# Running the first two row blocks of a graph layer jointly, with x and x2 kept in places of their own and prepared by a plan of turns

## The chip, the cores and the metric

One core of a Trainium2 chip runs the whole kernel, in float32 data with the matmuls in the `fp32r` form (a float32 value is split into a rounded high part and the rest, and three matmuls stand for one exact product). The metric is the device time of one execution in microseconds (us), lower is better. The engines are TensorE (PE), VectorE (DVE), ScalarE (ACT), GpSimd (POOL) and SyncE (SP, which here only issues DMAs). Each runs its own instructions strictly in order and waits on semaphores for the others.

## What is computed

```python
# x: [4096, 128], adj: [4096, 4096], x2: [4096, 128]
def _cxin_conv(x, a, eps, W, b):
    ax = a @ x
    h = ax + (1.0 + eps[0]) * ax
    for i in range(3):
        h = relu(h @ W[i].T + b[i])
    return h
# layer 1: both convolutions use the same adj
out1 = _cxin_conv(layernorm(x), adj, eps1, W1, b1)
out2 = _cxin_conv(x2,           adj, eps2, W2, b2)
x = x + concatenate((out1, out2), axis=1) @ Wm.T + bm
# layer 2: top-2 of 8 experts over layernorm(x), hidden 512, relu
x = x + mixture_of_experts(layernorm(x))
```

The two products `adj @ layernorm(x)` and `adj @ x2` are most of the work, and the change lies in how they begin.

## The kernel before

**Tiling.** The 4096 result rows are eight *blocks* of 512. For one block the 4096 inner elements are 32 k-tiles of 128, one per *turn*. A turn takes one 128x512 tile of adj, and TensorE does six matmuls with it: three (`Xh` with `Ah`, `Xh` with `Al`, `Xl` with `Ah`) for the half that belongs to `layernorm(x)` and three for the half of `x2`. They accumulate in two PSUM banks: `up0`, `up1` for even blocks, `acc0`, `acc1` for odd ones. The list `sums = [upP, acc]` names the two pairs.

**adj.** SP loads adj in chunks of 512 KB (two turns) into a ring of four, `raw`. ACT copies each tile to its high part `Ah` (`adj_high`), DVE subtracts to get the low part `Al` (`adj_low`), both in rings of four tiles. The split for turn t+3 is written at turn t, and `adj_high` of turn k waits until TensorE is done with turn k-4 (`gnn_done`), since it takes that tile's place.

**x and x2.** `Xh` and `Xl` hold all 32 k-tiles of both halves for the whole kernel. They are made during block 0 only, in eight *groups* of 512 rows, q = 0 to 7, four k-tiles each: SP loads a group of x into `th` and one of x2 into `rawx2` (two places each, so group q waits for group q-2), DVE takes the mean and variance (`variance`: 4 statistics and 7 small operations), ACT the square root, DVE the reciprocal with a correction step (5 small operations) and the scaling of four 128x128 tiles in `th` (`normalise`), ACT copies to `Xh`, and POOL subtracts for `Xl` (`x2_low`, `x_low`; DVE does it for x of group 0). In block 0, turns 4q-6 to 4q-4 do group q (`x_parts`), and TensorE waits before turn 4q for `x_lo` and `x2_lo` of q.

**Chain.** In the turns of block b, the layers of block b-1 run between the adj turns, one *stage* at a time by the table `CHAIN` (h0, three layers, merge, rows, norm, gates, top, rank), ending with POOL scattering rows to the experts' lists. Block 7 is followed by the experts' tiles. Each engine has a function `body` that walks `plan(b)`: stages, then `adj_high` or `adj_low`, and in block 0 the preparation of x. In block 0 there is no chain.

Names that the change touches: `plan`, `x_parts`, `SPLIT_W`, `load_x`, `load_adj`, `x2_low`, `x_low`, `gnn`, `adj_high`, `x_high`, `adj_low`, `variance`, `normalise`, `x_prepare`. Lines of before used below: L801 is DVE's low part of any tile (helper `low`), L674 ACT's high part of any tile (helper `high`), L539 to L541 the three matmuls (helper `three`), L470 and L475 POOL's low parts of x2 and x, L812 to L825 the variance, L832 to L840 the inverse root, L843 the scaling, L704 stage h0 of the chain, with which ACT takes a finished block out of PSUM.

Of the kernel before, what the change touches and what calls it, by code (L numbers as in the profile page):

```python
# [98 lines left out]
SPLIT_W = 26  # L99
X_AHEAD = 6  # L100


# [1045 lines left out]
```

## Time and profile before

| | |
|---|---|
| time, median of 3 | 656.0 us (655.56 to 660.65) |
| the profiled execution | 654.69 us, span 652.6 us |
| TensorE busy | 590.7 us, 91% of the span |
| VectorE busy | 397.1 us, 61% |
| ScalarE busy | 378.7 us, 58% |
| GpSimd busy | 199.7 us, 31% |
| granted TensorE clock, mean | 0.986 |
| HBM traffic | 190 GB/s over the span |

The page cuts the span into 40 slices of 16.3 us and prints the busy share of each in tenths:

```profile
PE   3776799999999998999999999999999969999980
...
DVE  6887857556755655665576577666456644344462
```

Read the first five digits of each row against the rest: there TensorE is at 3 to 7 tenths and DVE at 6 to 8, in all later slices TensorE is at nearly all. These first slices are block 0.

### The profile page before, as it was taken

The page shows a single profiled execution, that of the slowest core. Times are in us where ns is not written, and L with a number is a line of the kernel's source. Part 1 is how long each engine was busy: PE and PEld are TensorE (multiplying, and loading weights), DVE is VectorE, ACT ScalarE, POOL GpSimd, SP SyncE. Part 2 cuts the span into 40 slices and gives each one's busy share as a digit, 9 for nine tenths or more (in the row PEclk, how much of TensorE's full clock was granted, in tenths as well). Part 3 has the DMA queues.
Part 4 walks back from the last instruction along what each step waited for, and adds up shares of the span by engine and source line. Part 5 has one row for each costly group of instructions (what it writes and reads, how often), then busy time and mean ns, then how long its engine had stood idle before and what let it go on. Part 6 is the DMA issues. An engine that isn't in the chain of part 4 may idle for free.

```text
span 652.6 us, 9865 instructions
## 1 busy us (share of the span) xinstructions
PE 590.7 (91%) x2896; PEld 478.9 (73%) x2896; DVE 397.1 (61%) x1095; ACT 378.7 (58%) x724; POOL 199.7 (31%) x210
## 2 busy tenths in 40 slices
PE   3776799999999998999999999999999969999980
PEld 3444587788788786878878877787888868889870
DVE  6887857556755655665576577666456644344462
ACT  4334475566546546656664755665597738577660
POOL 3332511230150141024015012301535475545552
PEclk9899999999999999999999999999999989999996
DMA  7545354564474555356456475646758648876894
GB/s 290 174 144 174 138 191 135 183 204 160 150 207 154 176 172 176 134 172 210 161 177 177 163 219 162 213 142 208 232 168 255 192 127 245 260 245 216 261 307 145
DMA packets 46064, 124.29 MB, mean 190 GB/s; under 512 B 7136, under 2 KB 13024, under 8 KB 46016
## 3 DMA queue, kind: packets, MB, share of 16 engines
q1 hardware_dynamic: 41184, 113.84, 55.0%
q0 software_dynamic: 4544, 9.38, 3.9%
q8 instruction: 19, 0.31, 0.2%
q10 hardware_dynamic: 288, 0.52, 0.2%
q14 instruction: 29, 0.24, 0.1%
HBM read 106.02 MB, written 17.69 MB: 190 GB/s over the span
## 4 chain that ended last, share of the span: by engine, by line
PE 61%; DVE 15%; DMA 9%; issue 6%; ACT 4%; POOL 3%; SPq 0%; POOLq 0%; DVEq 0%; ACTq 0%
PE acc L539 8%; PE acc L540 8%; PE acc L541 8%; PE up L539 7%; PE up L540 7%; PE up L541 7%; DVE Al L801 4%; PE ty L629 4%; DMA results<-tyr,xr 4%; PE lay L539 3%; PE lay L541 3%; PE lay L540 2%; DMA wbuf<-wraw 2%; DMA xr<-slots 2%; POOL results L502 2%
## 5 line engine op out<-in xcount | busy, mean ns | idle before, releaser
L801 DVE TENSOR_TENSOR Al<-raw,Ah 128x512 fp32r<-128x512 f32 x256 | 181.3, 728 | 75.5 <-ACT Ah L674 73.9
L674 ACT ACTIVATE Ah<-raw 128x512 fp32r<-128x512 f32 x256 | 157.3, 631 | 89.0 <-PE acc L541 46.9
L539 PE MATMUL up<-Ah,Xh 128*128 128x512 f32 x256 | 106.3, 415 | 28.7 <-DVE Al L801 15.9
L502 POOL DMA_INDIRECT results<-tyr,xr x78 | 79.6, 1021 | 81.1 <-DVE tyr L1040 68.0
L539 PE MATMUL acc<-Ah,Xh 128*128 128x512 f32 x256 | 102.7, 401 | 0.0
L540 PE MATMUL up<-Al,Xh 128*128 128x512 f32 x256 | 102.2, 399 | 0.0
L541 PE MATMUL up<-Ah,Xl 128*128 128x512 f32 x256 | 102.0, 398 | 0.0
L494 POOL DMA_INDIRECT slots<-rowsrc,slots x64 | 69.3, 1083 | 105.5 <-DVE slots L934 83.9
L540 PE MATMUL acc<-Al,Xh 128*128 128x512 f32 x256 | 101.1, 395 | 0.0
L541 PE MATMUL acc<-Ah,Xl 128*128 128x512 f32 x256 | 101.1, 395 | 0.0
L539 PEld LDWEIGHTS up<-Ah,Xh 128*128 128x128 f32 x256 | 48.8, 190 | 49.7 <-DVE Al L801 21.1
L629 PE MATMUL ty<-th,wbuf 128*128 128x256 f32 x312 | 73.7, 379 | 0.0
L483 POOL COPY rowsrc<-rowsrc 128x512 f32<-128x512 f32 x8 | 11.9, 1486 | 201.0 <-DVE rowsrc L843 201.0
L801 DVE TENSOR_TENSOR ll<-hbuf,lh 128x512 fp32r<-128x512 f32 x48 | 33.2, 692 | 56.0 <-ACT lh L712 56.0
L746 ACT ACTIVATE th<-up,wbuf 128x256 f32<-128x256 f32 x156 | 61.6, 488 | 2.5 <-PE up L541 2.5
L629 PEld LDWEIGHTS ty<-th,wbuf 128*128 128x128 f32 x312 | 56.4, 190 | 6.1
L541 PEld LDWEIGHTS up<-Ah,Xl 128*128 128x128 f32 x256 | 48.7, 190 | 12.0
L541 PEld LDWEIGHTS acc<-Ah,Xl 128*128 128x128 f32 x256 | 48.0, 187 | 11.7
L540 PEld LDWEIGHTS up<-Al,Xh 128*128 128x128 f32 x256 | 49.0, 191 | 10.1
L539 PEld LDWEIGHTS acc<-Ah,Xh 128*128 128x128 f32 x256 | 48.0, 188 | 11.3
L540 PEld LDWEIGHTS acc<-Al,Xh 128*128 128x128 f32 x256 | 48.1, 188 | 10.9
L711 ACT ACTIVATE hbuf<-lay,smallS 128x512 f32<-128x512 f32 x48 | 33.9, 706 | 32.0 <-PE lay L541 32.0
(168 smaller groups left out, 866.9 us busy)
## 6 DMA issues: line engine op xcount, KB each, us to landing
raw<-adj_l SPq DMA_DIRECT2D x128, 512.0 KB, 3.6
wbuf<-wraw SPq DMA_DIRECT2D x39, 516.0 KB, 4.0
xr<-slots SPq DMA_DIRECT2D x39, 130.0 KB, 2.9
yin<-results SPq DMA_DIRECT2D x14, 256.0 KB, 4.8
slots<-empty SPq DMA_DIRECT2D x8, 390.0 KB, 4.6
th<-x_rows SPq DMA_DIRECT2D x8, 256.0 KB, 2.7
rawx<-x_rows SPq DMA_DIRECT2D x8, 256.0 KB, 3.0
xres<-x_rows SPq DMA_DIRECT2D x8, 256.0 KB, 4.1
```

Of the source, the lines that this page charges most:

```text
L483: nc.gpsimd.tensor_copy(rowsrc[1][:, :, 0:D], rowsrc[0][:, :, 0:D]).then_inc(rows_made, 1)
L494: pool.indirect_dma_start(out=slot_rows[:, :], in_=rowsrc[p // JT][:, p % JT, :], in_offset=None, out_offset=bass.IndirectOffsetOnAxis(ap= ...
L502: pool.indirect_dma_start(out=result_rows[:, :], in_=tyr[:, i % YR, a * D:a * D + D], in_offset=None, out_offset=bass.IndirectOffsetOnAxis ...
L539: pe.matmul(ps, wh, ih, start=start, stop=False)
L540: pe.matmul(ps, wh, il, start=False, stop=False)
L541: return pe.matmul(ps, wl, ih, start=False, stop=stop)
L629: last = pe.matmul(ty[:, 0:TS], wbuf[:, i % WR, HID + c * P:HID + c * P + P], th[:, i % 2 * 2 + c // 2, at], start=c == 0, stop=c == HC - 1)
L674: return nc.scalar.activation(dst, src, ACT.Copy)
L711: nc.scalar.activation(hbuf[:, half, :], lay[half][:, :], ACT.Relu, bias=bias)
L746: last = nc.scalar.activation(th[:, i % 2 * 2 + pair, at], upP[pair][:, at], ACT.Relu, bias=wbuf[:, i % WR, WS + c:WS + c + 1])
L801: return nc.vector.tensor_tensor(dst, src, f(hi), ALU.subtract)
```

## The change

The first two blocks share one sequence of turns. `JOINT` lists chunks as (block, chunk): the first twenty chunks (40 turns) hold all 16 of block 0 and four of block 1, which use the k-tiles of `Xh` and `Xl` that exist by then; the last twelve chunks (24 turns) are the rest of block 1. The chain of block 0 runs in those 24 turns (`FIRST_CHAIN`), in place of 32. x and x2 get places for all eight groups (`xraw`, `x2raw`), so their loads wait for nothing. The preparation is a table of steps by turn (`X_STEPS`); statistics and inverse of groups 2 and 3, 4 and 5, 6 and 7 are done in one pass, and the scaling moves from DVE to ACT, as four activations with scale and bias. In the first four turns TensorE does all x2 halves before the x halves.

```diff
-SPLIT_W = 26
-X_AHEAD = 6
+SPLIT_W = (30, 33)
+FIRST_CHAIN = {0: ["h0"], 2: ["layer1"], 4: ["layer2"], 7: ["layer3"], 10: ["merge"], 12: ["rows"], 13: ["norm_a"],
+               14: ["norm_b"], 16: ["normT"], 18: ["gates"], 20: ["top_a"], 21: ["top_b"], 23: ["rank"]}
+JOINT = [(0, 0), (0, 1), (1, 0), (0, 2), (0, 3), (1, 1), (0, 4), (0, 5), (0, 6), (0, 7), (1, 2), (0, 8), (0, 9),
+         (0, 10), (0, 11), (1, 3), (0, 12), (0, 13), (0, 14), (0, 15)] + [(1, c) for c in range(4, NC)]
+FIRST_TURNS = KC * 20
+X_LOADS = {2: 2, 4: 3, 5: 4, 6: 5, 8: 6, 9: 7}
+GROUPS = [(0,), (1,), (2, 3), (4, 5), (6, 7)]
+X_STEPS = {0: [(SQUARE, 1), (HIGH2, 1), (ROOT, 1)], 1: [(SCALE, 1), (HIGH2, 2)], 2: [(NORM, 1)], 3: [(HIGH, 1)],
+           4: [(SQUARE, 2), (HIGH2, 3)], 5: [(SQUARE, 3)], 6: [(ROOT, 2)], 7: [(SCALE, 2)], 8: [(NORM, 2)], 9: [(HIGH, 2)],
...
+           26: [(NORM, 7), (HIGH2, 7)], 28: [(HIGH, 7)]}
 def plan(b):
...
+    if b == 0:
+        return [(s, [s + AHEAD], [], None) for s in range(FIRST_TURNS)]
+    if b == 1:
+        return [(s, [s + AHEAD], FIRST_CHAIN.get(s - FIRST_TURNS, []), None) for s in range(FIRST_TURNS, 2 * KT)]
...
             def load_x(q):
-                if q >= 2:
-                    sp.wait_ge(x_lo, q - 1)
-                    sp.wait_ge(x2_lo, q - 1)
-                sp.dma_start(th[:, q % 2, :], x[q]).then_inc(x_in[q % 2], 16)
-                sp.dma_start(rawx2[:, q % 2, :], x2[q]).then_inc(x2_in[q % 2], 16)
+                sp.dma_start(xraw[:, q, :], x[q]).then_inc(x_in[q], 16)
+                sp.dma_start(x2raw[:, q, :], x2[q]).then_inc(x2_in[q], 16)
...
+            def gnn_first(s):
+                if s == 0:
+                    pe.wait_ge(x2_lo, 1)
+                    for r in range(JT):
+                        pe.wait_ge(adj_lo, r + 1)
+                        three(sums[0][1][:, :], Xh[:, r, D:2 * D], Xl[:, r, D:2 * D], Ah[:, r % RING, :],
+                              Al[:, r % RING, :], r == 0, False)
+                    pe.wait_ge(x_lo, 1)
+                three(sums[0][0][:, :], Xh[:, s, 0:D], Xl[:, s, 0:D], Ah[:, s % RING, :], Al[:, s % RING, :], s == 0, False)\
+                    .then_inc(gnn_done, 1)
...
+                elif step == NORM:
+                    u = [q in g for g in GROUPS].index(True)
+                    act.wait_ge(ln_done, u + 1)
+                    for t in range(JT):
+                        to = xraw[:, q, t * D:t * D + D]
+                        at = GROUPS[u].index(q) * JT + t
+                        last = nc.scalar.activation(to, to, ACT.Identity, bias=nrm[:, 6, at:at + 1],
+                                                    scale=nrm[:, 5, at:at + 1])
+                    last.then_inc(x_normed, 1)
...
+                elif step == SCALE:
+                    n = JT * len(GROUPS[q])
+                    inverse(q, n)
+                    nc.vector.scalar_tensor_tensor(out=nrm[:, 6, 0:n], in0=mean[:, 0:n], scalar=-1.0, in1=nrm[:, 5, 0:n],
+                                                   op0=ALU.mult, op1=ALU.mult).then_inc(ln_done, 1)
```

SQUARE is the statistics (and, for the last member of a pass, the variance) on DVE; ROOT the square root on ACT; SCALE the inverse on DVE with one more small operation, the bias; NORM the scaling on ACT; HIGH and HIGH2 the high parts of x and x2 on ACT, each followed on POOL by its low part. At a turn each engine first splits adj for turn t+3 and then does its part of the steps listed. TensorE waits for the low parts of group q before the first turn that uses it: turns 6, 12, 16, 22, 26, 32 and 36 for q = 1 to 7.

How the rows of the engines move. ACT first: one group in the middle of block 0 before (`Xh<-rawx` is the high part of x2, `Xh<-th` that of x, `nrm<-nrm` the square root):

```order
L674 ACTIVATE Xh<-rawx 128x4x128 [waits x2_in1]
L691 ACTIVATE nrm<-nrm 128x4 [waits ln_step]
L674 ACTIVATE Ah<-raw 128x512 [waits gnn_done,raw_in1] x2
L674 ACTIVATE Xh<-th 128x4x128 [waits ln_done]
L674 ACTIVATE Ah<-raw 128x512 [waits gnn_done,raw_in2] x2
```

ACT in turns 5 to 10 of the changed kernel, where groups 2 and 3 are under way:

```order
L744 ACTIVATE Ah<-raw 128x512 [waits gnn_done,raw_in0] x2
L765 ACTIVATE nrm<-nrm 128x8 [waits ln_step]
L744 ACTIVATE Ah<-raw 128x512 [waits gnn_done,raw_in1] x2
L772 ACTIVATE xraw<-xraw,nrm 128x128 [waits ln_done]
L772 ACTIVATE xraw<-xraw,nrm 128x128 x3
L744 ACTIVATE Ah<-raw 128x512 [waits gnn_done,raw_in2]
L744 ACTIVATE Xh<-xraw 128x4x128 [waits x_normed]
L744 ACTIVATE Ah<-raw 128x512 [waits gnn_done,raw_in2]
L772 ACTIVATE xraw<-xraw,nrm 128x128 [waits ln_done]
L772 ACTIVATE xraw<-xraw,nrm 128x128 x3
```

The square root now serves two groups, one or two adj tiles stand between a wait for DVE and the next, and four scalings per group are new on ACT. DVE before, from the inverse root of one group to the statistics of the next (`Al<-raw,Ah` is `adj_low`):

```order
L832 RECIPROCAL nrm<-nrm 128x4 [waits sd_done]
L834 TENSOR_TENSOR nrm<-nrm 128x4 [waits ln_step]
L836 TENSOR_TENSOR nrm<-nrm 128x4 [waits ln_step]
L838 TENSOR_SCALAR nrm<-nrm 128x4 [waits ln_step]
L840 TENSOR_TENSOR nrm<-nrm 128x4 [waits ln_step]
L843 TENSOR_SCALAR th<-th,mean,nrm 128x128 [waits ln_rstd]
L843 TENSOR_SCALAR th<-th,mean,nrm 128x128 x3
L801 TENSOR_TENSOR Al<-raw,Ah 128x512 [waits adj_hi] x3
L812 BN_STATS stats<-th 128x6 [waits x_in1]
```

The same place of the changed kernel (turns 7 to 11):

```order
L921 RECIPROCAL nrm<-nrm 128x8 [waits sd_done]
L923 TENSOR_TENSOR nrm<-nrm 128x8 [waits ln_step]
L925 TENSOR_TENSOR nrm<-nrm 128x8 [waits ln_step]
L927 TENSOR_SCALAR nrm<-nrm 128x8 [waits ln_step]
L931 TENSOR_TENSOR nrm<-nrm 128x8 [waits x_normed,ln_step]
L953 SCALAR_TENSOR_TENSOR nrm<-mean,nrm 128x8 [waits ln_rstd]
L887 TENSOR_TENSOR Al<-raw,Ah 128x512 [waits adj_hi] x3
L897 BN_STATS stats<-xraw 128x6 [waits x_in4]
L897 BN_STATS stats<-xraw 128x6 x3
```

The four scalings are gone from DVE, and the small operations work on eight columns for two groups; the adj tiles stand as before.

## Rows read from the trace of the kernel before

**Rows 1.** Busy time of the engines by stretch, with granted clock, DMA share and GB/s.
```profile
core 0: us, PE busy (x) PEld busy (x) DVE busy (x) ACT busy (x) POOL busy (x), PEclk, DMA share, GB/s
5.00:10.00 5.00, 0.02 (x1) 0.05 (x1) 4.39 (x13) 2.72 (x6) 1.01 (x1) 1.00 1.00 371
...
20.05:29.00 8.95, 8.54 (x28) 6.34 (x29) 7.29 (x19) 3.44 (x7) 3.86 (x3) 0.81 0.56 187
29.50:39.00 9.50, 6.62 (x25) 4.19 (x24) 7.81 (x25) 3.44 (x7) 2.73 (x2) 1.00 0.49 165
82.00:136.50 54.50, 54.41 (x247) 43.51 (x246) 33.96 (x90) 31.29 (x53) 12.22 (x14) 1.00 0.54 174
```

**Rows 2.** What TensorE waited for in 0 to 82 us: total, times, longest.
```profile
PE up L539 <- DVE Al L801: 15.3, 17, 1.5
PE up L539 <- DVE Xl L801: 10.0, 1, 10.0
PE up L539 <- POOL Xl L475: 2.8, 1, 2.8
```

**Rows 3.** Timeline of ACT, stage h0 of blocks 0 and 1: start, duration, instruction.
```profile
81.41 1.39 ACT L704 ACTIVATE lh<-up,eps1p 128x512 fp32r<-128x512 f32 x2
135.94 1.33 ACT L704 ACTIVATE lh<-acc,eps1p 128x512 fp32r<-128x512 f32 x2
```

**Rows 4.** Timeline of TensorE, start of turn 4 of block 0.
```profile
20.05 0.80 PE L539 MATMUL up<-Ah,Xh 128*128 128x512 f32 x1 [2.79 <-POOL Xl L475]
...
21.07 0.63 PE L541 MATMUL up<-Ah,Xl 128*128 128x512 f32 x1
21.50 0.63 PE L539 MATMUL up<-Ah,Xh 128*128 128x512 f32 x1
...
24.02 0.40 PE L540 MATMUL up<-Al,Xh 128*128 128x512 f32 x1
...
25.42 0.40 PE L540 MATMUL up<-Al,Xh 128*128 128x512 f32 x1
```

**Rows 5.** Timeline of DVE in the middle of block 0, one group of x.
```profile
26.56 3.08 DVE L801 TENSOR_TENSOR Al<-raw,Ah 128x512 fp32r<-128x512 f32 x2 [0.62 <-ACT Ah L674]
29.57 0.86 DVE L812 BATCH_NORM_STATS2 stats<-th 128x6 f32<-128x128 f32 x4
...
32.11 0.69 DVE L801 TENSOR_TENSOR Al<-raw,Ah 128x512 fp32r<-128x512 f32 x1 [0.79 <-ACT Ah L674]
32.72 0.17 DVE L832 RECIPROCAL nrm<-nrm 128x4 f32<-128x4 f32 x1
...
33.72 1.12 DVE L843 TENSOR_SCALAR th<-th,mean,nrm 128x128 f32<-128x128 f32 x4
```

**Rows 6.** Timeline of POOL in the same stretch.
```profile
26.09 1.30 POOL L475 TENSOR_TENSOR Xl<-th,Xh 128x512 fp32r<-128x512 f32 x1 [4.83 <-ACT Xh L674]
27.65 1.45 POOL L470 TENSOR_TENSOR Xl<-rawx,Xh 128x512 fp32r<-128x512 f32 x1 [0.26 <-ACT Xh L674]
```

**Rows 7.** Timeline of ACT at the start and at the weights' split.
```profile
6.24 1.13 ACT L674 ACTIVATE Ah<-raw 128x512 fp32r<-128x512 f32 x2
...
74.40 0.19 ACT L674 ACTIVATE wgh<-wgS 128x8 fp32r<-128x8 f32 x1
74.50 1.04 ACT L674 ACTIVATE Wsh<-stage_w 128x1024 fp32r<-128x1024 f32 x1
```

**Rows 8.** Timeline of DVE at the start, group 0 of x.
```profile
4.86 1.17 DVE L825 SCALAR_TENSOR_TENSOR nrm<-mom 128x4 f32<-128x4 f32 x1
6.37 0.18 DVE L832 RECIPROCAL nrm<-nrm 128x4 f32<-128x4 f32 x1 [0.34 <-ACT nrm L691]
...
7.37 1.11 DVE L843 TENSOR_SCALAR th<-th,mean,nrm 128x128 f32<-128x128 f32 x4
...
9.79 1.29 DVE L801 TENSOR_TENSOR Al<-raw,Ah 128x512 fp32r<-128x512 f32 x2
```

**Rows 9.** The page's groups of instructions: a biased activation of 128x256.
```profile
L746 ACT ACTIVATE th<-up,wbuf 128x256 f32<-128x256 f32 x156 | 61.6, 488 | 2.5 <-PE up L541 2.5
```

More of the change, by code:

```diff
@@ L110, in plan @@
         split = [t + AHEAD] if t + AHEAD < KT or b < BLOCKS - 1 else []
-        stages = [x for x in CHAIN.get(t, []) if b > 0 and (x != "close" or b == CLOSED)]
+        stages = [x for x in CHAIN.get(t, []) if x != "close" or b == CLOSED]
         turns.append((t, split, stages, -1 if b == BLOCKS - 1 and t == TURN_AHEAD else None))
     return turns
-def x_parts(g):
-    first = {q: max(0, JT * q - X_AHEAD) for q in range(1, BLOCKS)}
-    return [(q, g - first[q]) for q in range(1, BLOCKS) if 0 <= g - first[q] < 3]
 def gnn_mixture(nc, adj, x, x2, wsm, wraw, wg, small, out, keepd, xs, ys):
@@ L783, in _ @@
             act.wait_ge(const_step, 3)
-            act.activation(nrm[:, 1, :], ones[:, 0:JT], ACT.Sqrt).then_inc(root_ready, 1)
-            x_high(0, 0)
-            for k in range(AHEAD - 1):
+            act.activation(nrm[:, 1, 0:JT], ones[:, 0:JT], ACT.Sqrt).then_inc(root_ready, 1)
+            x_step(HIGH2, 0)
+            x_step(ROOT, 0)
+            adj_high(0, 0)
+            x_step(NORM, 0)
+            adj_high(0, 1)
+            x_step(HIGH, 0)
+            for k in range(2, AHEAD):
                 adj_high(0, k)
-            x_high(0, 1)
-            adj_high(0, AHEAD - 1)
             bodies(act, body)
@@ L803, in adj_low, with squares @@
             def adj_low(b, k):
-                dve.wait_ge(adj_hi, KT * b + k + 1)
+                dve.wait_ge(adj_hi, (k if isinstance(b, int) and b < 2 else KT * b + k) + 1)
                 low(Al[:, k % RING, :], raw[:, (k // KC) % RAW, (k % KC) * NB:(k % KC + 1) * NB],
                     Ah[:, k % RING, :]).then_inc(adj_lo, 1)
-            def variance(use, src):
+            def squares(use, src, first, last_one):
+                for t in range(JT):
+                    last = nc.vector.bn_stats(stats[:, first + t, :], src[t])
+                if last_one:
+                    last.then_inc(ln_step, 1)
@@ L839, in normalise @@
                 dve.wait_ge(ln_step, base + 8)
-                nc.vector.tensor_tensor(nrm[:, 5, :], nrm[:, 3, :], nrm[:, 2, :], ALU.mult).then_inc(ln_rstd, 1)
+                wait(dve, x_normed, sum(len(g) for g in GROUPS[:use]) if isinstance(use, int) else BLOCKS)
+                nc.vector.tensor_tensor(nrm[:, 5, 0:n], nrm[:, 3, 0:n], nrm[:, 2, 0:n], ALU.mult).then_inc(ln_rstd, 1)
                 dve.wait_ge(ln_rstd, use + 1)
+            def normalise(use, dst, src):
+                inverse(use, JT)
@@ L1084, in body @@
                         tiles(tile)
-            for part in range(2):
-                x_prepare(0, part)
-            adj_low(0, 0)
-            x_prepare(0, 2)
-            for k in range(1, AHEAD):
+            x_step(SQUARE, 0)
+            x_step(SCALE, 0)
+            for k in range(2):
+                adj_low(0, k)
+            dve.wait_ge(x_hi, 1)
+            nc.vector.tensor_tensor(Xl[:, 0:JT, 0:D], raw_x(0), f(high_x(0)), ALU.subtract).then_inc(x_lo, 1)
+            for k in range(2, AHEAD):
                 adj_low(0, k)
```

227 lines of the change are left out of this document (132 added, 95 removed).

## The prediction, made before the changed kernel was run

> **What bounds the kernel now.** I read the busy shares by stretch first. From 82.0 to 136.5 us (block 1 with the chain of block 0) TensorE is busy 54.41 of 54.50 us at clock 1.00, with DVE at 33.96 and ACT at 31.29 [rows 1]: TensorE is the bound there, and it stays so in the later blocks. In block 0 it is not: in one period of 9.50 us TensorE is busy 6.62, DVE 7.81 [rows 1]. Then the waits of TensorE: in the first 82 us it waits 28.1 us, 10.0 for the very first tile, 2.8 for x of group 1, 15.3 in 17 pieces of at most 1.5 us for DVE's low parts [rows 2]. The edit works on these 82 us, so I need what a turn costs at full rate. From 24.02 to 25.42 six matmuls start, that is 1.40 us a turn, 0.233 a matmul; at the start of turn 4 one takes 21.50 - 21.07 = 0.43, so a turn takes 2.56 us, at the lower of the two clock levels, 1.2 GHz [rows 4]. Block 0 has 32 turns, 44.8 us of work, in the 10.0 to 82 us.
>
> The clock marks are the h0 stages: ACT begins to take out block 0 at 81.41 and block 1 at 135.94 [rows 3]. The time between, 54.53 us, is 32 turns (44.8) and 9.7 of chain work on TensorE.
>
> Why a group costs 9.5 us where its four turns need 5.6 is seen on DVE, in the period that begins at 26.56 [rows 5]: two low parts in 3.08, statistics 0.86, variance 0.9 (30.43 to 31.32, where the next wait begins), a wait of 0.79 for ACT, a low part 0.6, inverse 1.0 (32.72 to 33.72), scaling 1.12, another low part 0.6, and a wait of some 0.6 as in the first row [rows 5]. Two undisturbed low parts take 1.29 [rows 8]; the 3.08 fall in the time of POOL's two subtractions, 26.09 to 29.10 [rows 6]. So POOL's pair costs DVE 1.8 us per group, and DVE and ACT, each in order, hand a group to each other at 1.4 us of idle DVE per group.
>
> **The change part by part.** *After the joint turns.* Block 1 has 24 turns left in place of 32: 54.53 - 8 x 1.40 = 43.3 us from h0 of block 0 to h0 of block 1, if the chain in 24 turns costs TensorE no wait. It gets little tighter: the stages keep nearly their distances, only layer 2 comes two turns behind layer 1 and not three. DVE's work in that stretch falls by eight low parts to 33.96 - 8 x 0.65 = 28.8 in 43.3, so it has room; I take no wait (up to 2 us is in the range). All that follows is only shifted.
>
> *Start.* Before, TensorE begins at 10.0, when x of group 0 is ready [rows 2]. Now it can begin with x2 at the first low part of adj. DVE's variance of group 0 still ends at 6.03 (4.86 + 1.17, stretched by POOL) and the inverse starts at 6.37 and lasts 1.0 [rows 8]; with the new bias operation (0.2, as its small neighbours) DVE comes to `adj_low(0)` at 7.6, since the scaling of 1.11 [rows 8] is gone from it: first matmul at about 8.3. The x2 halves of four turns take 12 x 0.43 = 5.1 us at the lower clock, the x halves 12 x 0.233 = 2.8 at the higher: turn 4 can start at 16.5, and turns 4 and 5 belong to block 1 and need no new x. Turn 6 needs x of group 1. Its chain: ACT's `adj_high(4)` waits for turn 0 (about 14), DVE's low part to 15.3, POOL's x2 of group 2 lies then on the port to 16.6, inverse to 17.6. The new scaling on ACT is in no row of before. By L674, 8 columns take 0.19 and 1024 take 1.04, so 128 columns some 0.3, and a pair of 512 saves 2 x 0.63 - 1.13 = 0.13 by overlap [rows 7]: four take 0.3 + 3 x 0.2 = 0.9. Bound above: four of 128x256 out of PSUM, 4 x 0.49 = 1.96 [rows 9]; below: as many columns in one piece, 0.6. I take 0.9, which is nearest to the same source and shape. So x is scaled at 18.5, one adj tile 0.6, high part 0.6, POOL 1.3: turn 6 starts at 21.0. Before, turn 4 started at 20.05 [rows 4], so two turns have been won here less 1 us.
>
> *Turns 6 to 28.* ACT per four turns: 4 x 0.6 for adj, 2 x 0.6 high parts, 0.9, 0.1: 4.6 of 5.6, not the bound (with 1.96 for the scaling 5.7, even with TensorE). DVE per four turns: four low parts 2.6, statistics 0.86, half of one variance and one inverse with its new operation (0.9 + 1.0 + 0.2)/2 = 1.05, together 4.5. On top come POOL's two subtractions of 1.3 [rows 6], which the change leaves in number. If each stops DVE in full, 7.1 us or 1.78 a turn; if it costs what it does before, 1.8, then 6.3 or 1.57. DVE is busier than before, so a subtraction will mostly find it at work, but the statistics run beside POOL; I take 6.6, 1.65 a turn, which is above 1.40, so DVE still paces. The ring of four lets TensorE lag and catch up, and the last groups are spread over more turns (from turn 17 to 28 only three groups' high parts remain in twelve turns), so I let DVE pace turns 6 to 16, 11 x 1.65 = 18.1, to 39.1, and TensorE the 23 that are left, 32.2, to 71.3. The weights' split at turn 33 is POOL work of 2.6 us in which DVE waits; TensorE has three turns in hand, I add 0.9. h0 starts 0.7 before the last turn ends: 71.5.
>
> Here a rule speaks against the change. VectorE and GpSimd stand still for each other in whole instructions [rows 5, 6]. The Trainium skill (SBUF — State Buffer, SBUF: two separate sides) states it as an exclusive lock on a shared port pair, taken for the full instruction by a DVE operation with two SBUF inputs or a GpSimd one. By that rule every one of the 11 subtractions in turns 4 to 28 costs DVE its full 1.3 us, the 1.78 of above, and the sum would be 3 to 4 us worse than mine; by the row's 1.8 us a pair it would be 1 us better.
>
> *Loads.* All x loads now go out early: ten chunks and eight groups, 9.4 MB by about turn 12 (near 31 us), against a best stretch of 371 GB/s at a DMA share of 1.00 [rows 1]. 9.4 MB at 371 GB/s are 25 us from the first landing near 3, in time, and each x group is listed several turns ahead of its use. Until h0 it is 24 chunks, 4.2 MB of x and 0.5 of weights, 17.3 MB in 70 us, 247 GB/s. I cost it at nothing; its cover is some 3 us.
>
> *Sum.* h0 of block 0 from 81.4 to 71.5 is 9.9, eight turns fewer behind it 11.2: 21.1 us. The span goes from 652.6 to 631.5, the profiled execution from 654.7 to 633.6. The median of the runs shown is 1.3 above the profiled execution, so I forecast 635.0.
>
> **The rivals.**
>
> *A. The preparation keeps its old pace.* The hand-overs between DVE and ACT cost as much as before, because DVE falls behind ACT's waits by more than the turn that the plan leaves between them. Then group 7 is ready where it was, at about 74.8 (POOL after 73.5), four turns follow to 80.4, h0 at 79.7: gain 1.7 + 11.2 = 12.9, median 643. For it: DVE's load of 6.6 is the larger part of the 9.5. Against it: 1.12 of scaling, half the small operations and most of the 1.4 idle go away by construction.
>
> *B. TensorE is never starved after turn 6.* 21.0 + 34 x 1.40 - 0.7 = 67.9: gain 24.7, median 631.3. Needs POOL's subtractions nearly hidden; rows 5 speak against.
>
> *C. Slower: the clock.* The waits of TensorE fall so that the granted clock stays at 1.2 GHz in the joint turns. Before, the clock had fallen after one idle piece of 2.79 us [rows 4], with 0.81 over the next stretch, while idle pieces up to 1.5 us in the regular periods left it at 1.00 [rows 1, 2]. A turn in the low level costs 1.16 us more; from 18 such turns on the gain of 21.1 is gone, and with all 36 turns from turn 4 on the time would be about 655 - 11.2 + 27 = 671. The Trainium skill (TensorE: Matmul & The Clock Gate, HAM oscillation) has the clock drop for idle gaps and come back with work, which the row at 20.05 shows. I see no gap over 2 us in my sum behind turn 6.
>
> *D. The gain is lost later.* The compressed chain delays block 1 or 2 (norm against the scatters of the block before, layers two turns apart), or the head start meets a wait that was hidden. It would have to eat 15 us; DVE and ACT at about 60% of those stretches [rows 1] speak against. 649 to 655.
>
> **How the numbers follow.** The forecast with 1.78 to 1.57 a turn and up to 2 us for the chain and for loads gives 631 to 641: 0.74. A 0.12, B 0.07, D 0.04, C 0.03. The likeliest is 635.0. The range of 8 in 10 reaches from 629.5 to 643, over A and B in part. About 1% (6.6 us) is what a measurement of this kernel can tell from no change: faster than 649.4 is the forecast, A, B: 0.93; within 1% most of D: 0.04; slower, C: 0.03.
>
> **What would show it.** First matmul near 8.3 and turn 6 near 21; the h0 rows at 71.5 and 114.8, and 54.6 apart from then on; TensorE's waits for DVE's low parts in the first 72 us down from 15.3 to about 4 to 6, still with POOL's subtractions inside stretched low parts; four scalings on ACT near 0.9 us; no clock below 1.00 after turn 6. Wrong would be an h0 of block 1 more than 45 us after that of block 0 (the chain), TensorE waiting for POOL's low parts at turns 12 or 16 (the plan is late), ACT waiting on x loads (DMA), or a later block longer than before.

## The result, and the profile after

The changed kernel takes 628.35 us (median of 4 runs, 626.17 to 629.5) against 657.01 for the kernel before (4 runs): a ratio of 0.956 [0.953, 0.959], faster. The forecast was 635.0, in a range from 629.5 to 643.0; the time is 6.6 us better than the forecast and 1.2 us below the range. The profiled execution takes 628.78 us, its span is 627.0 us, against 652.6 before.

Lines of after used below: L887 is DVE's low part of any tile, L744 ACT's high part of any tile, L589 to L591 the three matmuls, L522 and L517 POOL's low parts of x and x2, L772 the scaling on ACT, L787 stage h0. From the page after: engines, and the slices of TensorE, VectorE and the clock.

```profile
PE 580.8 (93%) x2896; PEld 480.1 (77%) x2896; DVE 382.0 (61%) x1032; ACT 389.3 (62%) x753; POOL 202.4 (32%) x210
...
PE   4888999999999999999999999999999799999980
...
DVE  5777767666666655765755577575465734444473
...
PEclk9999999999999999999999999999999989999996
```

TensorE stands at 4, 8, 8, 8 tenths where it stood at 3, 7, 7, 6, 7: block 0 is fuller, not full. TensorE's busy time fell too, from 590.7 to 580.8, though it has the same work. That is the first sign of something that the prediction did not have.

The marks in time, stage h0 of blocks 0 to 3, in ACT's timeline after (those of before: [rows 3]):

```profile
77.64 1.37 ACT L787 ACTIVATE lh<-up,eps1p 128x512 fp32r<-128x512 f32 x2
120.25 1.31 ACT L787 ACTIVATE lh<-acc,eps1p 128x512 fp32r<-128x512 f32 x2 [1.18 <-PE acc L591]
173.81 1.37 ACT L787 ACTIVATE lh<-up,eps1p 128x512 fp32r<-128x512 f32 x2
227.48 1.31 ACT L787 ACTIVATE lh<-acc,eps1p 128x512 fp32r<-128x512 f32 x2
```

With these and the later marks of both traces the 25.6 us of span divide so:

| stretch | before | after | gain | forecast |
|---|---|---|---|---|
| start to h0 of block 0 | 81.41 | 77.64 | 3.8 | 9.9 |
| h0 of block 0 to h0 of block 1 | 54.53 | 42.61 | 11.9 | 11.2 |
| h0 of block 1 to h0 of block 7 | 331.35 | 323.24 | 8.1 | 0 |
| h0 of block 7 to the end | 185.29 | 183.54 | 1.8 | 0 |
| span | 652.6 | 627.0 | 25.6 | 21.1 |

Two misses of opposite sign: the start brought 6.1 us less than forecast, and the six later blocks, which the change doesn't touch, 8.1 us more. Each later block is shorter by about 1.05 us (53.56 where it was 54.61). One stretch of before, h0 of block 3 to h0 of block 4, lasts 56.65, 2 us over its neighbours; VectorE stands idle there for 3.75 us with nothing ahead of it that the profile shows. All kernels with the old order have such a stall in that block (2.0 to 2.3 us, and 4.4 in before_placed_as_after), none with the new plan has it; its cause is open.

**The start.** TensorE's timeline after, the first matmul of the kernel and those that open turns 4, 6, 12, 17 and 26 (six matmuls a turn, counted from the first):

```profile
8.29 0.77 PE L589 MATMUL up<-Ah,Xh 128*128 128x512 f32 x1 [8.29 <-DVE Al L887]
...
17.15 0.39 PE L589 MATMUL acc<-Ah,Xh 128*128 128x512 f32 x1
...
22.83 0.50 PE L589 MATMUL up<-Ah,Xh 128*128 128x512 f32 x1 [1.80 <-POOL Xl L522]
...
33.50 0.50 PE L589 MATMUL up<-Ah,Xh 128*128 128x512 f32 x1 [1.67 <-POOL Xl L522]
...
41.80 0.50 PE L589 MATMUL up<-Ah,Xh 128*128 128x512 f32 x1
...
58.76 0.47 PE L589 MATMUL up<-Ah,Xh 128*128 128x512 f32 x1 [0.76 <-DVE Al L887]
```

| | forecast | measured | lost |
|---|---|---|---|
| first matmul | 8.3 | 8.29 | 0.0 |
| turn 6 begins | 21.0 | 22.83 | 1.8 |
| turns 6 to 16 | 18.1 (1.65 each) | 18.97 (1.72) | 0.9 |
| turns 17 to 25 | 12.6 (1.40) | 16.96 (1.88) | 4.4 |
| turn 26 to h0 | 19.8 | 18.88 | -0.9 |

So 4.4 of the 6.1 us lie in nine turns in which TensorE was to be the bound and wasn't. From turn 26 on it is. The busy times of the engines in turns 6 to 16 and in turns 17 to 25, in the columns of [rows 1]:

```profile
22.83:41.80 18.97, 16.45 (x67) 12.01 (x67) 15.47 (x53) 10.64 (x25) 5.54 (x4) 1.00 0.62 209
41.80:58.76 16.96, 14.31 (x55) 9.62 (x55) 12.90 (x31) 12.07 (x27) 5.61 (x4) 1.00 0.53 179
```

In neither is VectorE busy throughout: 15.47 of 18.97 us and 12.90 of 16.96, that is 1.41 and 1.43 a turn. And the load per turn does not fall from turn 17 on: POOL has four subtractions in nine turns as it had in eleven, and ACT is busy 1.34 a turn where it was 0.97.

The waits after, 0 to 76 us (total, times, longest), where for TensorE [rows 2] had 15.3, 10.0 and 2.8; the 11.9 contain the 8.29 ahead of the first matmul:

```profile
DVE Al L887 <- ACT Ah L744: 16.1, 19, 2.1
PE up L589 <- DVE Al L887: 11.9, 8, 8.3
...
PE up L589 <- POOL Xl L522: 3.5, 2, 1.8
...
PE acc L589 <- DVE Al L887: 0.7, 1, 0.7
```

**The scaling on ACT** was in no row of before. It is in ACT's timeline after:

```profile
7.33 1.63 ACT L772 ACTIVATE xraw<-xraw,nrm 128x128 f32<-128x128 f32 x4
...
15.35 0.63 ACT L744 ACTIVATE Ah<-raw 128x512 fp32r<-128x512 f32 x1 [1.21 <-PE up L591]
...
18.73 1.65 ACT L772 ACTIVATE xraw<-xraw,nrm 128x128 f32<-128x128 f32 x4 [1.71 <-DVE nrm L953]
...
20.81 0.61 ACT L744 ACTIVATE Xh<-xraw 128x512 fp32r<-128x512 f32 x1
```

Four activations of 128x128 take 1.64, nearer to the upper bound of 1.96 than to the 0.9 that I took. The scaling of group 1 ends at 20.38 where the forecast had 18.5: it begins 1.1 late (18.73 for 17.6) and lasts 0.7 longer. It begins late because the chain to it starts with ACT's high part for turn 4, which waits for TensorE's turn 0 until 15.35, not until about 14.

**POOL still stops DVE.** DVE's timeline after (three low parts of adj, then one):

```profile
44.42 3.80 DVE L887 TENSOR_TENSOR Al<-raw,Ah 128x512 fp32r<-128x512 f32 x3 [0.35 <-ACT Ah L744]
...
48.92 1.55 DVE L887 TENSOR_TENSOR Al<-raw,Ah 128x512 fp32r<-128x512 f32 x1
```

and POOL's in the same stretch:

```profile
43.94 1.30 POOL L522 TENSOR_TENSOR Xl<-xraw,Xh 128x512 fp32r<-128x512 f32 x1 [4.47 <-ACT Xh L744]
45.20 1.75 POOL L517 TENSOR_TENSOR Xl<-x2raw,Xh 128x512 fp32r<-128x512 f32 x1
48.61 1.31 POOL L522 TENSOR_TENSOR Xl<-xraw,Xh 128x512 fp32r<-128x512 f32 x1 [1.66 <-ACT Xh L744]
```

An undisturbed low part takes 0.69 [rows 5]. The one at 48.92 takes 0.86 more, beside a subtraction that has 1.00 us left to run; POOL pays as well, 1.75 in place of 1.30. The Trainium skill (SBUF — State Buffer, SBUF: two separate sides) states that GpSimd and VectorE share a pair of ports under an exclusive lock, held for the whole instruction. These rows agree with it.

**The later blocks.** Six adjacency matmuls of block 3 after; [rows 4] had 1.40 us for six:

```profile
199.94 0.39 PE L589 MATMUL acc<-Ah,Xh 128*128 128x512 f32 x1
200.17 0.39 PE L590 MATMUL acc<-Al,Xh 128*128 128x512 f32 x1
...
201.30 0.39 PE L589 MATMUL acc<-Ah,Xh 128*128 128x512 f32 x1
```

Here it is 1.36. The median from one start to the next over all adjacency matmuls is 0.234 us before and 0.227 after (called the step below), with the granted clock at 1.00 in both. A later block has 192 such matmuls: 1.3 us at most, and the block is 1.05 shorter. The computation and the order are the same; what differs is where the tiles lie in SBUF. The compiled programs place `Xh` at byte 160352 of a partition before and at 156544 after, `Ah` at 28800 in both.

### The profile page after: what moved, and what is told of

It reads as the page before. It is cut to its first block, busy times and chain, and to the rows that moved or that the text cites. A ratio compares the mean times of both kernels' runs of the same rounds, so it can differ in the third digit from the quotient of the medians.

```text
span 627.0 us, 9840 instructions
## 1 busy us (share of the span) xinstructions
PE 580.8 (93%) x2896; PEld 480.1 (77%) x2896; DVE 382.0 (61%) x1032; ACT 389.3 (62%) x753; POOL 202.4 (32%) x210
## 4 chain that ended last, share of the span: by engine, by line
PE 65%; DVE 11%; DMA 9%; ACT 5%; issue 5%; POOL 3%; SPq 1%; POOLq 0%; DVEq 0%; ACTq 0%
PE up L589 9%; PE up L591 8%; PE up L590 8%; PE acc L589 8%; PE acc L591 8%; PE acc L590 8%; PE ty L699 4%; DMA results<-tyr,xr 4%; DMA wbuf<-wraw 4%; PE lay L590 3%; PE lay L591 3%; PE lay L589 3%; DVE Al L887 2%; POOL results L549 2%; ACT Ah L744 1%
## 5 line engine op out<-in xcount | busy, mean ns | idle before, releaser
L887 DVE TENSOR_TENSOR Al<-raw,Ah 128x512 fp32r<-128x512 f32 x256 | 180.2, 724 | 74.4 <-ACT Ah L744 72.9
L744 ACT ACTIVATE Ah<-raw 128x512 fp32r<-128x512 f32 x256 | 157.3, 631 | 84.0 <-PE up L591 41.8
L589 PE MATMUL up<-Ah,Xh 128*128 128x512 f32 x256 | 103.7, 405 | 16.4 <-DVE Al L887 12.7
L549 POOL DMA_INDIRECT results<-tyr,xr x78 | 82.9, 1063 | 76.2 <-DVE tyr L1139 63.1
L589 PE MATMUL acc<-Ah,Xh 128*128 128x512 f32 x256 | 101.7, 397 | 0.7 <-DVE Al L887 0.7
L591 PE MATMUL up<-Ah,Xl 128*128 128x512 f32 x256 | 100.9, 394 | 0.0
L590 PE MATMUL up<-Al,Xh 128*128 128x512 f32 x256 | 100.8, 394 | 0.0
L591 PE MATMUL acc<-Ah,Xl 128*128 128x512 f32 x256 | 99.9, 390 | 0.0
L590 PE MATMUL acc<-Al,Xh 128*128 128x512 f32 x256 | 99.8, 390 | 0.0
L589 PEld LDWEIGHTS up<-Ah,Xh 128*128 128x128 f32 x256 | 48.6, 190 | 32.4 <-issue 9.9
L530 POOL COPY rowsrc<-rowsrc 128x512 f32<-128x512 f32 x8 | 11.9, 1484 | 184.6 <-DVE rowsrc L938 184.6
L887 DVE TENSOR_TENSOR ll<-hbuf,lh 128x512 fp32r<-128x512 f32 x48 | 33.2, 692 | 54.4 <-ACT lh L795 54.4
L589 PEld LDWEIGHTS acc<-Ah,Xh 128*128 128x128 f32 x256 | 48.1, 188 | 11.9 <-DVE Al L887 1.9
L591 PEld LDWEIGHTS up<-Ah,Xl 128*128 128x128 f32 x256 | 48.6, 190 | 10.6
L591 PEld LDWEIGHTS acc<-Ah,Xl 128*128 128x128 f32 x256 | 48.0, 188 | 10.3
L589 PE MATMUL up<-tTh,wsplit 128*128 128x256 f32 x156 | 50.8, 326 | 1.8 <-DVE wsplit L887 1.1
```

The lines of the kernel that those rows point to most:

```text
L530: nc.gpsimd.tensor_copy(rowsrc[1][:, :, 0:D], rowsrc[0][:, :, 0:D]).then_inc(rows_made, 1)
L549: pool.indirect_dma_start(out=result_rows[:, :], in_=tyr[:, i % YR, a * D:a * D + D], in_offset=None, out_offset=bass.IndirectOffsetOnAxis ...
L589: pe.matmul(ps, wh, ih, start=start, stop=False)
L590: pe.matmul(ps, wh, il, start=False, stop=False)
L591: return pe.matmul(ps, wl, ih, start=False, stop=stop)
L744: return nc.scalar.activation(dst, src, ACT.Copy)
```

## The experiments

Ratios are to the kernel before, run on the same chip beside each group of kernels, with 95% intervals.

### The place of Xh and Xl

```diff
# before_placed_as_after: the kernel before, rawx2 taken from ahead of Xh to behind Xl
-        rawx2 = sb("rawx2", [P, 2, NB])
+        moved = sb("moved", [P, 72])
# after_placed_as_before: the changed kernel, ahead of gS, and so of Xh and Xl, but behind Ah and Al
+        moved = sb("moved", [P, 952])
```

`moved` is a tile that nothing uses.

> The kernel before, unchanged, for a second trace beside the next three, to see what the step from one adj matmul to the next is here. In the first traces it was 0.234 us before and 0.227 after the change (median of start to start), which makes a later block 54.6 or 53.6 us long. Theory P (the step hangs on where Xh and Xl lie in SBUF, which the change has moved by 3808 bytes): 0.234 again, blocks 54.6. Theory Q (the step differs from one chip or execution to the next, whatever the kernel): anything between 0.227 and 0.234, and the same as in the other three runs of this job.

> The kernel before with Xh and Xl at the SBUF addresses that they have in the changed kernel (rawx2 behind Xl, 288 bytes put in front); nothing else changes. P: step 0.227, later blocks 53.6 us, the whole about 7 us (1.1%) faster than before. Q: as before_again, ratio 1.00.

> The changed kernel with Xh and Xl at the addresses that they have before (3808 bytes put in front of them). P: step 0.234, later blocks 54.6, about 635 to 636 us. Q: unchanged, about 628 us, ratio about 0.956.

The kernel before once more, unedited: 656.9 us, 1.002 [0.999, 1.004]. With `Xh` where the changed kernel has it: **649.05 us, 0.989** [0.986, 0.992]. The changed kernel with `Xh` where the kernel before has it: **637.06 us, 0.970** [0.967, 0.974]. Each trace has the step of its place, not of its order. ACT's h0 rows of before_placed_as_after:

```profile
134.97 1.31 ACT L705 ACTIVATE lh<-acc,eps1p 128x512 fp32r<-128x512 f32 x2
188.55 1.37 ACT L705 ACTIVATE lh<-up,eps1p 128x512 fp32r<-128x512 f32 x2
```

and of after_placed_as_before:

```profile
77.15 1.39 ACT L788 ACTIVATE lh<-up,eps1p 128x512 fp32r<-128x512 f32 x2
120.50 1.33 ACT L788 ACTIVATE lh<-acc,eps1p 128x512 fp32r<-128x512 f32 x2 [1.19 <-PE acc L592]
175.14 1.39 ACT L788 ACTIVATE lh<-up,eps1p 128x512 fp32r<-128x512 f32 x2
```

The same block lasts 53.58 in the old kernel at the new place and 54.64 in the new kernel at the old place. It is no other engine: over one whole block the two kernels' other engines do the same, and TensorE alone is shorter. Busy time over one block of before_placed_as_after:

```profile
135.00:188.50 53.50, 53.10 (x246) 43.45 (x245) 33.88 (x89) 32.31 (x53) 10.89 (x13) 1.00 0.56 175
```

and of after_placed_as_before:

```profile
175.20:229.80 54.60, 54.31 (x246) 43.45 (x245) 33.98 (x90) 32.54 (x53) 11.19 (x13) 1.00 0.55 173
```

So the part of the ratio that is the change's doing, with the place held, is 0.970, where 635.0 of 656.0 was 0.968. The rest is the place.

### Which place

An unused tile of a few bytes a partition (8 float32 values are 32 bytes) moves what is declared behind it:

```diff
# before_32_bytes and after_32_bytes, both ahead of gS
+        moved = sb("moved", [P, 8])
# after_64_bytes: the changed kernel, ahead of gS
+        moved = sb("moved", [P, 16])
# tiles_64_bytes: ahead of tTh, and ahead of gS (tiles_128_bytes: 16 ahead of wsplit, 8 ahead of tTh, 8 ahead of gS)
+        moved = sb("moved", [P, 8])
+        moved2 = sb("moved2", [P, 8])
# adj_tiles_32_bytes: ahead of Ah, and behind Al (adj_tiles_32_at_128: 8 and 24)
+        moved = sb("moved", [P, 8])
+        moved2 = sb("moved2", [P, 8])
# all_tiles_128_bytes: the changed kernel, ahead of Ah
+        moved = sb("moved", [P, 32])
```

> The kernel before with 32 bytes put in front of Xh and Xl: their address goes from 32 over a multiple of 64 to a multiple of 64, and from 160352 to 160384. Theory P1 (what counts is whether the address is a multiple of 64 bytes): step between adj matmuls 0.227 us, later blocks 53.6, ratio about 0.989 as in before_placed_as_after. Theory P2 (what counts is the region, 3808 bytes further down): step 0.234, blocks 54.6, ratio 1.00.

> The changed kernel with 32 bytes in front of Xh and Xl, from a multiple of 64 to 32 over one. P1: step 0.234, later blocks 54.6, about 637 us as in after_placed_as_before. P2: 0.227 and 628 to 629 us.

32 bytes are worth over 1% both ways: the old kernel falls to 647.72 us, 0.989 [0.986, 0.993], the new one rises to 635.55, 0.971 [0.966, 0.976]. I then looked for a rule in alignment. First that all operands be multiples of 64 bytes, then of 128.

> The changed kernel with the experts' input tiles tTh and tTl (and the tensors behind them) moved by 32 bytes, to multiples of 64, Xh and Xl stay on a multiple of 64. In the matmuls of the experts' first layer tTh and tTl are the moving operand, the weights wsplit already lie on a multiple of 64. Theory S (only the stationary operand's address counts): steps of 0.125, 0.120 and 0.119 us as before, the same time within 0.3%. Theory M (the moving operand's counts too): steps shorter by 3%, at most 468 x 0.004 = 1.7 us gained.

> The changed kernel with Ah and Al, the moving operands of the adj matmuls, put to 32 bytes over a multiple of 64; Xh and Xl, the stationary ones, stay on a multiple of 64. S: step 0.227 us, time as the changed kernel within 0.3%. M: step 0.234, some 7 to 8 us slower.

> The changed kernel with 64 bytes in front of Xh and Xl, so that they lie at 156608, 64 over a multiple of 128; no other operand of the adj matmuls moves. Theory R128 (fast when the stationary operand lies on a multiple of 128 bytes): step 0.234, later blocks 54.6, 636 to 637 us. Theory O (in the two runs of before it was another tensor that moved): 0.227, 628 to 629 us.

> The changed kernel with Ah and Al, the moving operands, at 32 bytes over a multiple of 128, and Xh and Xl at 156672, a multiple of 128. S (the stationary operand alone counts): step 0.227, 628 to 629 us. M (the moving operand counts too): 0.234, 636 us.

> The changed kernel with wsplit, tTh and tTl of the experts' first layer on multiples of 128 (before 64 and 32 over one), Xh and Xl at 156672, also a multiple of 128. If the rule holds for any matmul: steps of the first layer from 0.125, 0.120, 0.119 to about 0.115, at most 468 x 0.005 = 2.3 us gained, 626 to 628 us. If it matters only for moving operands of 512 columns: 628 us.

All five are slow: 637.14, 636.17, 637.18, 637.66 and 635.52 us, ratios 0.971 to 0.974. Both alignment readings fell. The last pair asked whether it is the place itself, or the distance between the operands.

> The changed kernel with an unused tile of 128 bytes a partition ahead of Ah: Ah, Al and all that is declared behind them, Xh and Xl too, stand 128 bytes on, so the distance from Ah to Xh is that of the changed kernel and the place itself isn't (Xh at 156672 in place of 156544). The computation is the same. Theory A, it is the distance between the operands that counts: blocks of 53.6 us, 0.227 us from one matmul of the adjacency to the next, 628 us. Theory B, it is the place of Xh itself, and of the places tried the two quick ones (156544 and 160384) both leave 128 when divided by 256 where this one leaves 0: blocks of 54.6 us, steps of 0.232 to 0.234, 636 us.

> The version with three edits (the scaling on VectorE, wider spacing of the tiles, block 1 a turn earlier; 634.9 us with Xh at 156672) with Xh and Xl another 128 bytes on, at 156800, which leaves 128 when divided by 256, as the two quick places did. The computation is the same. Theory B of the run beside it (the place of Xh itself, modulo 256): steps of 0.227 us, blocks of 53.6 us, 626 to 628 us. Theory C, neither the distance nor this remainder is the rule, and two quick places of six were found by luck: steps of 0.232 to 0.234 us and 634 to 636 us.

Both are quick, at 0.962 [0.958, 0.966] and 0.960 [0.956, 0.965]. all_tiles_128_bytes has `Xh` at 156672, the very place that was slow in tiles_128_bytes, but `Ah` has moved along. Its block from h0 of block 1 to that of block 2 in ACT's timeline, 53.75:

```profile
120.87 1.31 ACT L788 ACTIVATE lh<-acc,eps1p 128x512 fp32r<-128x512 f32 x2 [1.19 <-PE acc L592]
174.62 1.37 ACT L788 ACTIVATE lh<-up,eps1p 128x512 fp32r<-128x512 f32 x2
```

| Ah | Xh | distance, modulo 256 | step, us | kernels |
|---|---|---|---|---|
| 28800 | 160352 | 224 | 0.234 | before, after_placed_as_before |
| 28800 | 160384 | 0 | 0.227 | before_32_bytes |
| 28800 | 156544 | 0 | 0.227 | after, before_placed_as_after |
| 28800 | 156576 | 32 | 0.233 | after_32_bytes |
| 28800 | 156608 | 64 | 0.233 | after_64_bytes, tiles_64_bytes, best_version |
| 28832 | 156608 | 32 | 0.233 | adj_tiles_32_bytes |
| 28832 | 156672 | 96 | 0.234 | adj_tiles_32_at_128 |
| 28800 | 156672 | 128 | 0.232 | tiles_128_bytes, best_128 |
| 28928 | 156672 | 0 | 0.227 | all_tiles_128_bytes |
| 28800 | 156800 | 0 | 0.227 | best_at_156800 |

All ten placements agree with: the step is 0.227 where the distance from the streamed tile to the stationary one is a multiple of 256 bytes, and 0.232 to 0.234 otherwise (`Al` and `Xl` lie whole multiples of 256 from `Ah` and `Xh`). The rule was read from the placements, and one run, all_tiles_128_bytes, forecast its time by the distance; the other reading of that pair, the place of `Xh` alone, is excluded by the placements with `Xh` at 156672. What in the chip makes it so is open.

The rule does not hold for all operands. The chain's matmuls `lay<-lh,Wsh` read neither `Ah` nor `Xh`, and from `Wsh` to `lh` it is 45056 bytes before and after, by the sizes of the tiles between, a multiple of 256. Yet their median step is 236 ns before and 226 after, and 227 in before_32_bytes, where `lh` and `Wsh` stand as before and only tiles behind them moved. In all_tiles_128_bytes, which moved the two apart by 128 more, it is 235, and in after_64_bytes, where neither moved, 229. So the place of a tile can slow matmuls that don't read it, and the distance of a matmul's own two tiles is not the whole cause.

### Who scales x, and who stops whom

> The changed kernel with the scaling of x done by DVE, at the same turns, by four tensor_scalar operations of 1.1 us a group in place of ACT's four activations of 1.64 us. Theory A (the joint turns are paced by hand-overs in which ACT's 1.64 us stands in the path; DVE has slack): h0 of block 0 at 74 to 77 in place of 77.6, time 625 to 628. Theory B (DVE is the pacer, as the prediction had it, and moving 1.1 us a group off it was a gain): 1.1 us more for each of the six groups in the region, h0 at 82 to 84, time 633 to 635.

```diff
# scaling_on_dve: NORM is taken from ACT's list of steps and done on VectorE
+                        last = nc.vector.tensor_scalar(to, to, nrm[:, 5, at:at + 1], nrm[:, 6, at:at + 1], ALU.mult, ALU.add)
```

629.38 us, 0.960 [0.957, 0.963], against 628.35: h0 of block 0 at 78.30, from 77.64. Neither theory had this. The first matmul is 1.45 later (9.74), and 0.8 of it is won back. In the 38 us from 23 on VectorE is busy 34.83 and ACT 17.40, after it was 30.17 and 24.78. The 1.64 us a group (1.11 on DVE, [rows 8]) hinder about as much on the one as on the other; that they stand on ACT is not what makes the turns slow. Nor is VectorE's own work what paces the changed kernel: by that theory h0 would have come at 82 to 84.

> The changed kernel with POOL's subtractions for Xl left out, a memset to zero in their place (so the low part of x and x2 is missing from the result); memsets of POOL stood beside DVE's low parts of unchanged length in the trace of before. Theory A (DVE is held up by POOL's subtractions, and that paces the joint turns): DVE's low parts go back to 0.69 us each and h0 of block 0 comes at 70 to 73 in place of 77.6, 621 to 624 us. Theory B (the hand-overs between DVE and ACT and ACT's scaling pace them): h0 at 75.5 to 77.5, 626 to 628 us.

```diff
# no_low_part_on_pool: both subtractions, of x and of x2
-                nc.gpsimd.tensor_tensor(Xl[:, JT * q:JT * q + JT, 0:D], raw_x(q), f(high_x(q)), ALU.subtract)\
-                    .then_inc(x_lo, 1)
+                nc.gpsimd.memset(f(Xl[:, JT * q:JT * q + JT, 0:D]), 0.0).then_inc(x_lo, 1)
```

624.73 us, 0.954 [0.951, 0.958]. The low parts of x and x2 are missing from its result. h0 of block 0 in its ACT timeline:

```profile
73.10 1.37 ACT L785 ACTIVATE lh<-up,eps1p 128x512 fp32r<-128x512 f32 x2
```

and TensorE's, where turns 6, 17 and 26 begin:

```profile
21.41 0.50 PE L587 MATMUL up<-Ah,Xh 128*128 128x512 f32 x1 [1.05 <-POOL Xl L521]
...
39.26 0.50 PE L587 MATMUL up<-Ah,Xh 128*128 128x512 f32 x1
...
54.45 0.47 PE L587 MATMUL up<-Ah,Xh 128*128 128x512 f32 x1 [0.61 <-DVE Al L885]
```

POOL's subtractions cost 4.5 us in all (77.64 - 73.10). Not all of that is VectorE held up: the memset in their place takes 0.52 where a subtraction takes 1.3, and TensorE's waits for POOL fall with it, from 3.5 to 2.0. The sum had more for the subtractions, (6.6 - 4.5)/4 a turn over turns 6 to 16, 5.8; in those turns they cost 1.1, for without them the eleven turns still take 17.85 us, 1.62 each. Turns 17 to 25 still take 15.2 us in place of 16.96, 1.69 each, so 2.6 of the 4.4 us lost in them are left: there DVE waits for ACT and ACT for DVE. DVE's waits for ACT's high parts rise, to 22.1 us in the first 75 where the changed kernel has 16.1 in the first 76:

```profile
DVE Al L885 <- ACT Ah L742: 22.1, 27, 2.0
PE up L587 <- DVE Al L885: 11.8, 6, 8.9
```

> The changed kernel with another JOINT: the four chunks of block 1 stand directly behind the first four chunks of block 0 (0,0 0,1 1,0 1,1 0,2 0,3 1,2 1,3), the steps of x at the same turns. Groups 1 to 5 are then needed at turns 8, 16, 20, 24, 28 in place of 6, 12, 16, 22, 26. Theory A (TensorE loses its 2.0 and 1.8 us before turns 6 and 12 because the group is not ready): both waits go, h0 of block 0 at 74 to 76, 625 to 627 us. Theory B (whatever it waits for there, the low parts of adj behind it are paced by DVE and ACT, so the time comes back as waits for them): h0 at 77 to 78, 628 us.

```diff
# block1_early
-JOINT = [(0, 0), (0, 1), (1, 0), (0, 2), (0, 3), (1, 1), (0, 4), (0, 5), (0, 6), (0, 7), (1, 2), (0, 8), (0, 9),
-         (0, 10), (0, 11), (1, 3), (0, 12), (0, 13), (0, 14), (0, 15)] + [(1, c) for c in range(4, NC)]
+JOINT = [(0, 0), (0, 1), (1, 0), (1, 1), (0, 2), (0, 3), (1, 2), (1, 3), (0, 4), (0, 5), (0, 6), (0, 7), (0, 8), (0, 9),
+         (0, 10), (0, 11), (0, 12), (0, 13), (0, 14), (0, 15)] + [(1, c) for c in range(4, NC)]
```

628.6 us, 0.959 [0.957, 0.961]: no change. TensorE's waits for POOL's low parts, 3.5 us, are gone, and those for DVE's are longer by 3.1, in the first 75 us:

```profile
PE up L589 <- DVE Al L887: 12.9, 8, 8.7
...
PE acc L589 <- DVE Al L887: 2.8, 4, 0.9
```

The waits at turns 6 and 12 were where the lag of DVE and ACT showed, not its cause.

### The joint turns by themselves

> The changed kernel with block 0 in its own 32 turns and block 1 behind it in 32, the chain of block 0 spaced as before; x and x2 keep their places, the start with x2 first, the two-group passes and the scaling on ACT stay, the steps are moved to turns that are in time for turn 4q. Theory A (the preparation of x paces the first stage, and the eight turns of block 1 fill its gaps): h0 of block 0 at 72 to 76, block 1 53.5 us long, 634 to 637 us. Theory B (with the new preparation TensorE paces, joint turns add little): h0 of block 0 at 66 to 68, the whole at 627 to 629 us as with joint turns.

```diff
# not_joint: x prepared by the table of steps, scaling on ACT; no joint turns; the chain back in 32 turns (the table of steps is fitted to that)
-FIRST_TURNS = KC * 20
+JOINT = [(0, c) for c in range(NC)] + [(1, c) for c in range(NC)]
+FIRST_TURNS = KC * 16
```

646.76 us, 0.987 [0.984, 0.991]. This is 18.4 us above the changed kernel and not to be told from the old kernel at the quick place, 0.989 [0.986, 0.992]. h0 of block 0 is at 85.59, 4 us later than before the change. The turns wait for POOL's x, in four pieces of 4 to 5 us, and in the stretches around them the granted clock is low. Its waits of TensorE in the first 83 us, and its busy times in four stretches:

```profile
PE up L588 <- POOL Xl L521: 19.0, 4, 5.2
```

```profile
20.00:30.00 10.00, 6.17 (x21) 4.98 (x22) 6.28 (x22) 4.32 (x10) 1.26 (x1) 0.83 0.45 158
30.00:40.00 10.00, 6.01 (x17) 4.45 (x16) 3.53 (x8) 5.64 (x13) 2.99 (x2) 0.70 0.59 210
50.00:60.00 10.00, 6.12 (x19) 4.94 (x20) 3.10 (x4) 6.60 (x15) 2.99 (x2) 0.66 0.40 147
70.00:80.00 10.00, 7.78 (x22) 6.16 (x23) 4.26 (x5) 5.75 (x13) 3.94 (x3) 0.66 0.15 52
```

So the plan and the longer hand-over alone bring nothing that can be measured; the eight turns of block 1 are what covers the preparation. (The table of steps was written anew for this kernel, and another table was not tried.) In the changed kernel no idle piece of TensorE from turn 6 to h0 of block 0 is above 1.8 us, and the clock is at 1.00 there throughout. This is rival C's mechanism, in a kernel where the gaps are nearly three times as long. The Trainium skill (TensorE: Matmul & The Clock Gate, HAM oscillation) has the clock drop for idle gaps; the four stretches, at 0.66 to 0.83, agree.

### The three edits together

The scaling of groups 1 to 7 on DVE, block 1 early and wider spacing of the tiles, with `Xh` at two slow places, and in best_at_156800 (above) at a quick one:

> The other JOINT, the tiles on multiples of 64, and the scaling of groups 1 to 7 on DVE (group 0 stays on ACT, where it does not delay the first low part of adj). If the waits before turns 6 and 12 and ACT's scaling are in the path: h0 of block 0 at 72 to 75, 622 to 625 us. If DVE and POOL pace the stretch whatever the order: 626 to 628 us.

> tiles_128_bytes with block 1's four chunks behind the first four of block 0 and the scaling of groups 1 to 7 on DVE. By best_version (h0 of block 0 at 78.1 with the slow step) the fast step gives h0 at 76 to 77, then 53.6 a block: 625 to 628 us.

635.95 us, 0.970 [0.968, 0.973], and 634.94, 0.970 [0.967, 0.974]. At the quick place it is 628.23, 0.960 [0.956, 0.965], the same as the changed kernel's 628.35. The edits bring nothing that can be measured; I found no version that beats it.

## Why the prediction was right or wrong

**Start, first matmul at 8.3: right** (8.29).

**Turn 6 at 21.0: mis-sized by 1.8,** in two terms. "ACT's `adj_high(4)` waits for turn 0 (about 14)" was 15.35, which makes the scaling begin 1.1 late. The scaling itself, 0.9 taken from within 0.6 to 1.96, measured 1.64: the estimate came from how the time of one instruction grows with its columns, and four short ones in a row don't follow that. From the end of the scaling to turn 6 it took 2.45 where I had 2.5.

**DVE at 1.65 a turn in turns 6 to 16: the number came near (1.72), by luck.** The terms were VectorE's own work, 4.5 in four turns, and 2.1 for POOL's subtractions, with nothing for waits. In these turns VectorE is busy 1.41 a turn and idle for 3.5 us, most of it in waits for ACT's high parts, while ACT waits 8.3 us for VectorE's small operations. By the terms, leaving the subtractions out (4.5/4 = 1.13 a turn, less than TensorE's 1.40) would bring these turns from 18.1 to 15.4; it brought them from 18.97 to 17.85 (no_low_part_on_pool). So POOL's term was too large, and the waits between DVE and ACT, put at nothing, filled its place. The rule of full stops, 1.78 a turn, was near for the same reason.

**"I let DVE pace turns 6 to 16 … and TensorE the 23 that are left": this step failed,** by 4.4 us. Turns 17 to 25 took 1.88 each, slower than the turns before them. I had counted how many groups' high parts are left, and took the load to fall; per turn it did not (above), and DVE's and ACT's waits for one another were not in the sum. Without POOL's subtractions 1.8 us of the 4.4 go, and the other 2.6 stay as waits between ACT and DVE (no_low_part_on_pool). What exactly in the table of steps makes these turns slower than turns 6 to 16 was not tried apart.

**24 turns of block 1 in 43.3: right.** 42.61 in the changed kernel, and 43.35 at the old place of `Xh`, where the 1.40 a turn of the estimate holds. The tighter chain costs nothing.

**"All that follows is only shifted": this step failed, and it put the time below the range.** It left the later blocks at 54.6 and they took 53.6; the gain behind h0 of block 1 was 8.1 and 1.8 us where it had none. The missing term is the place of `Xh` and `Xl`. The change moves them 3808 bytes down: `rawx2`, 4096 bytes ahead of them, is gone, and the tiles of the statistics are 288 bytes larger. By the pairs the place is worth 7.9 us (656.9 to 649.05) in the old kernel and 8.7 in the new (637.06 to 628.35). Without it the forecast of 635.0 would have stood 2 us below the measured 637.06, so the gain of the change itself was forecast slightly too large, 21.1 where 637.06 and 656.9 give 19.8. Of the 8.1 us, 2 are the stall of before in block 3. The last 1.8 us are not shown to be the place: no adjacency matmul runs behind h0 of block 7, and that stretch differs by 1.0 between two traces of the unedited kernel before (185.29 and 186.27).

**The loads: right.** In the first 76 us ACT waits once for x2 (2.0 us) and once for adj (1.4), DVE once for x (3.3), all at the start; no later turn waits for a load.

**The rivals.** B, with 631.3, is nearest to the time and is not what happened: h0 of block 0 came at 77.64, and B needs 67.9. A named the right mechanism for what the start lost (the hand-overs between DVE and ACT) and was too dark, 79.7 for the same mark. C did not come in the changed kernel, D neither.

## What to carry to other kernels

When a change moves tiles in SBUF, compare the step of the matmuls in a stretch that the change doesn't touch: 3% of the step were over 1% of this kernel, as much as many an edit is meant to bring, and an unused tile of 32 bytes turned it on or off. To know what the change itself does, run it at the old place too. And where two or three engines in order hand a group around, a sum of the busiest one's work is a lower bound: take the turn at which the last group leaves them, and let TensorE be the bound only from there.

## What was not expected of the hardware

- The step of the adjacency matmuls (fp32r, 512 columns, a 128x128 stationary tile) depends on where tiles lie in SBUF: 0.227 us with the distance of the two operands a multiple of 256 bytes, 0.232 to 0.234 at distances of 32, 64, 96, 128 and 224 more, at a granted clock of 1.00 in both. Matmuls of the chain, whose own tiles had not moved, changed with it, 236 ns to 227.
- Four activations of 128x128 with scale and bias from SBUF take 1.64 us in a row, as against 0.61 for one copy of 128x512, which has as many elements.
- A subtraction on POOL and one on DVE that meet cost both: POOL 1.75 in place of 1.30, DVE 1.55 in place of 0.69.
